# Expert-mixture kernel on one core: block features summed from undivided exponentials, the gate row broadcast from the selector itself

### What does this kernel compute?

```python
mask = x.sum(-1) != 0
scores = jnp.where(mask, jnp.einsum('bld,d->bl', x, aw), -jnp.inf)
p = jax.nn.softmax(scores, axis=-1)
feature = jnp.einsum('bl,bld->bd', p, x)
g_h = jax.nn.relu(jnp.einsum('bd,hdk->bhk', feature, gW1) + gb1)
gate = jax.nn.softmax(jnp.einsum('bhk,hke->bhe', g_h, gW2) + gb2, axis=-1)[jnp.arange(b), D]
h1 = jax.nn.relu((jnp.einsum('bd,edk->ebk', feature, eW1) + eb1[:, None]) * inv1[:, None] + bn1_b[:, None])
h2 = jax.nn.relu((jnp.einsum('ebk,eko->ebo', h1, eW2) + eb2[:, None]) * inv2[:, None] + bn2_b[:, None])
rep = jnp.einsum('be,ebo->bo', gate, h2)
out = jax.nn.softmax((jnp.einsum('bo,hoc->bhc', rep, hW) + hb)[jnp.arange(b), D], axis=-1)
```

### What was edited?

The probabilities are no longer divided. `softmax_norm` goes; PE turns the exponentials as soon as ACT has written them (`exp_ready`), and ACT's exponentials lose their accumulator output. Behind each x row in the ring stand four more columns, the first of them set to one at the start; the products over the second half of the features run over 385 columns, so that the last column of `feat_ps` collects the sum of the exponentials of each batch row. At the end of a block DVE takes the reciprocal of that column, and both copies to `rows` multiply by it. ACT's copy now waits for this reciprocal (`norm_ready`) where it waited for the products.

`pick_gate` and its 16 copies go; the product takes column q of `sel` itself, read with step 0 over 128 columns, as its stationary operand. The place of this product on PE is the same (after the second unit of the c panel). PE's first instruction also waits for `sel` and for the column of ones.

```diff
         ADD_SLOT = {unit_of(c, "c", q, 1) + 2: (c, q) for c in range(NCH) for q in range(E) if (c, q) != (NCH - 1, E - 1)}
-        PICK_SLOT = {unit_of(c, "c", q, 0): (c, q) for c in range(NCH) for q in range(E)}
+        GATE_SLOT = {unit_of(c, "c", q, 1): (c, q) for c in range(NCH) for q in range(E)}
...
-        xring = sb("xring", [P, RING_ROUNDS, CG, 2, DM])
+        xring = sb("xring", [P, RING_ROUNDS, CG, 2, DM + 4])
+        x_in = xring[:, :, :, :, 0:DM]
...
-        expsum = sb("expsum", [ROUND_TILES, 2])
-        recip = sb("recip", [ROUND_TILES, 2])
         prob = sb("prob", [P, 2, L])
+        norm = sb("norm", [P, 1])
...
-        sel = sb("sel", [P, E])
-        pick = sb("pick", [P, P], F32R)
+        sel = sb("sel", [P, E], F32R)
...
-                    sp.dma_start(xring[:, r % RING_ROUNDS, j, :, :],
+                    sp.dma_start(x_in[:, r % RING_ROUNDS, j, :, :],
                                  x_v[b, rb, :, j, :, :]).then_inc(x_loaded[r % RING_ROUNDS][j], 16)
...
                     last = nc.scalar.activation(prob[0:ROUND_TILES, h, :], soft_ps[0:ROUND_TILES, L * h:L * h + L], ACT.Exp,
-                                                bias=neg_max[:, r % 2, h:h + 1], accum_out=expsum[:, h:h + 1])
+                                                bias=neg_max[:, r % 2, h:h + 1])
                 last.then_inc(exp_ready, 1)
...
             def copy_rows(b):
-                act.wait_ge(feat_added, (b + 1) * BLOCK_ROUNDS)
-                nc.scalar.activation(rows[:, 0:DM // 2], feat_ps[:, 0, 0:DM // 2], ACT.Copy).then_inc(rows_a, 1)
+                act.wait_ge(norm_ready, b + 1)
+                nc.scalar.activation(rows[:, 0:DM // 2], feat_ps[:, 0, 0:DM // 2], ACT.Copy,
+                                     scale=norm[:, :]).then_inc(rows_a, 1)
...
+            nc.vector.memset(xring[:, :, :, :, DM:DM + 1], 1.0).then_inc(ones_set, 1)
...
-            def softmax_norm(r):
-                dve.wait_ge(exp_ready, r + 1)
-                nc.vector.reciprocal(recip[:, :], expsum[:, :]).then_inc(recip_ready, 1)
-                dve.wait_ge(recip_ready, r + 1)
-                nc.vector.tensor_tensor(prob[0:ROUND_TILES, :, :], prob[0:ROUND_TILES, :, :],
-                                        recip[:, :].unsqueeze(2).to_broadcast([ROUND_TILES, 2, L]),
-                                        ALU.mult).then_inc(prob_ready, 1)
-
             def copy_rows(b):
                 dve.wait_ge(feat_added, (b + 1) * BLOCK_ROUNDS)
-                nc.vector.tensor_copy(rows[:, DM // 2:DM], feat_ps[:, 1, 0:DM // 2]).then_inc(rows_b, 1)
+                if b:
+                    dve.wait_ge(rows_a, b)
+                nc.vector.reciprocal(norm[:, :], feat_ps[:, 1, DM // 2:DM // 2 + 1]).then_inc(norm_ready, 1)
+                dve.wait_ge(norm_ready, b + 1)
+                nc.vector.tensor_scalar(rows[:, DM // 2:DM], feat_ps[:, 1, 0:DM // 2], norm[:, :], None,
+                                        ALU.mult).then_inc(rows_b, 1)
...
-            def pick_gate(c, q):
-                n = E * c + q
-                if n:
-
-                    dve.wait_ge(gate_bc_ready, n)
-                nc.vector.tensor_copy(pick[:, :], sel[:, q:q + 1].to_broadcast([P, P])).then_inc(pick_ready, 1)
...
             def turn_probs(r):
-                pe.wait_ge(prob_ready, r + 1)
+                pe.wait_ge(exp_ready, r + 1)
...
-                            last = nc.tensor.matmul(feat_ps[32 * j:32 * j + 32, half, 0:DM // 2],
+                            last = nc.tensor.matmul(feat_ps[32 * j:32 * j + 32, half, 0:DM // 2 + half],
                                                     pwin[:, 2 * j + i, at:at + 32],
-                                                    xring[:, r % RING_ROUNDS, j, i, DM // 2 * half:DM // 2 * (half + 1)],
+                                                    xring[:, r % RING_ROUNDS, j, i,
+                                                          DM // 2 * half:DM // 2 * (half + 1) + half],
...
             def gate_broadcast(c, q):
                 n = E * c + q
-                pe.wait_ge(pick_ready, n + 1)
                 pe.wait_ge(gateT_ready, c + 1)
...
-                nc.tensor.matmul(gate_bc, pick[:, :], gateT[:, :], start=True, stop=True).then_inc(gate_bc_ready, 1)
+
+                nc.tensor.matmul(gate_bc, sel[:, q:q + 1].to_broadcast([P, P]), gateT[:, :], start=True, stop=True).then_inc(gate_bc_ready, 1)
```

More of the change, by code:

```diff
@@ L255, in rec_kernel @@
         exp_ready = sem("exp_ready")
-        recip_ready = sem("recip_ready")
-        prob_ready = sem("prob_ready")
+        ones_set = sem("ones_set")
+        norm_ready = sem("norm_ready")
         prob_turned = sem("prob_turned")
@@ L284, in rec_kernel @@
         gateT_ready = sem("gateT_ready")
-        pick_ready = sem("pick_ready")
         gate_bc_ready = sem("gate_bc_ready")
@@ L428, in sum_rows @@
                         act.wait_ge(mask_ready, r - 1)
-                    nc.scalar.activation(copy_out[:, t % 2, :], xring[:, r % RING_ROUNDS, j, i, :], ACT.Copy,
+                    nc.scalar.activation(copy_out[:, t % 2, :], x_in[:, r % RING_ROUNDS, j, i, :], ACT.Copy,
                                          accum_out=rowsum[:, r % 2, t:t + 1]).then_inc(summed, 1)
@@ L626, in score_tiles @@
                     nc.vector.tensor_tensor_reduce(
-                        out=prod_out[:, t % 2, :], in0=xring[:, r % RING_ROUNDS, j, i, :], in1=aw_bc[:, :], scale=1.0,
+                        out=prod_out[:, t % 2, :], in0=x_in[:, r % RING_ROUNDS, j, i, :], in1=aw_bc[:, :], scale=1.0,
                         scalar=0.0, op0=ALU.mult, op1=ALU.add, accum_out=score[:, r % 2, t:t + 1]).then_inc(scored, 1)
@@ L810, in _ @@
                 score_tiles(r, range(3, 5))
-                if r:
-                    softmax_norm(r - 1)
                 if r == BLOCK_ROUNDS + 1:
@@ L822, in _ @@
             softmax_max(FIRST_ROUNDS - 1)
-            softmax_norm(FIRST_ROUNDS - 1)
             split_lo(0)
@@ L844, in _ @@
                     softmax_max(r - 1)
-                if third == 2 and FIRST_ROUNDS < r <= ROUNDS:
-                    softmax_norm(r - 1)
                 split_lo(s + AHEAD)
@@ L863, in _ @@
                     head_norm(0)
-                if s in PICK_SLOT:
-                    pick_gate(*PICK_SLOT[s])
                 if s in ADD_SLOT:
@@ L1012, in _ @@
             pe.wait_ge(ident_ready, 1)
+            pe.wait_ge(preset, 1)
+            pe.wait_ge(ones_set, 1)
             turn_scores(0)
@@ L1037, in _ @@
                     head_logits(0)
-                if s - 1 in PICK_SLOT:
-                    gate_broadcast(*PICK_SLOT[s - 1])
+                if s in GATE_SLOT:
+                    gate_broadcast(*GATE_SLOT[s])
                 if third == 0 and FIRST_ROUNDS <= r - 2 < ROUNDS:
```

### Where does the old version spend its time?

How to read it: one execution, slowest core, us unless ns; L and a number is a source line. 1 busy time by engine, 2 the same in 40 slices (tenths; PEclk the granted TensorE clock), 3 DMA queues, 4 the chain that set the end, 5 groups by cost and what they waited for, 6 DMA issues and landing times.

```text
span 599.7 us, 11283 instructions
## 1 busy us (share of the span) xinstructions
PE 509.0 (85%) x4191; PEld 416.2 (69%) x4191; DVE 482.8 (81%) x961; ACT 455.3 (76%) x1007; POOL 81.3 (14%) x118
## 2 busy tenths in 40 slices
PE   0456555746999999999998989999999999999995
PEld 0111121212978787887777878889999999999995
DVE  6989999997899898888999999475376766667664
ACT  5989999996899888988999986555545665665651
POOL 0000000001112020210111111111211222221200
PEclk9987897698899999999999989999999999999998
DMA  8999999989999999999899944455555566566520
GB/s 315 400 364 402 401 401 401 389 337 385 405 392 395 386 391 394 385 385 354 326 346 347 334 118 155 123 182 157 175 160 155 172 190 193 166 191 187 170 81 0
DMA packets 52339, 168.05 MB, mean 280 GB/s; under 512 B 4797, under 2 KB 5041, under 8 KB 52285
## 3 DMA queue, kind: packets, MB, share of 16 engines
q1 hardware_dynamic: 36012, 100.88, 44.1%
q0 software_dynamic: 16128, 66.07, 33.6%
q10 hardware_dynamic: 144, 0.39, 0.2%
HBM read 167.32 MB, written 0.00 MB: 279 GB/s over the span
## 4 chain that ended last, share of the span: by engine, by line
PE 52%; DVE 23%; DMA 11%; issue 8%; ACT 4%; SPq 1%; ACTq 0%; DVEq 0%
DVE prod_out L626 15%; PE z_ps L875 14%; PE z_ps L876 14%; PE z_ps L877 14%; DMA xring<-in_r_x_dram 11%; PE feat_ps L937 4%; PE z_ps L906 4%; DVE wlo L614 3%; ACT copy_out L429 2%; ACT whi L414 2%; DVE h_hi L682 1%; DVE score L626 0%; SPq L355 0%; DVE h L702 0%; DVE feat_lo L661 0%
## 5 line engine op out<-in xcount | busy, mean ns | idle before, releaser
L626 DVE CUSTOM_DVE_ANT_0 prod_out<-xring,aw_bc 128x768 bf16<-128x768 f32 x256 | 233.2, 947 | 7.1 <-DMA xring<-in_r_x_dram 6.5
L429 ACT ACTIVATE copy_out<-xring 128x768 bf16<-128x768 f32 x256 | 212.6, 832 | 10.3 <-DMA xring<-in_r_x_dram 9.3
L875 PE MATMUL z_ps<-feat_hi,whi 128*128 128x256 f32 x720 | 207.3, 288 | 2.5 <-DVE feat_lo L661 1.2
L876 PE MATMUL z_ps<-feat_lo,whi 128*128 128x256 f32 x720 | 204.3, 284 | 0.0
L877 PE MATMUL z_ps<-feat_hi,wlo 128*128 128x256 f32 x720 | 204.2, 284 | 0.0
L614 DVE TENSOR_TENSOR wlo<-wraw,whi 128x1152 fp32r<-128x1152 f32 x106 | 143.4, 1353 | 74.5 <-ACT whi L414 73.0
L414 ACT ACTIVATE whi<-wraw 128x1152 fp32r<-128x1152 f32 x106 | 122.8, 1158 | 56.9 <-PE z_ps L877 56.1
L875 PEld LDWEIGHTS z_ps<-feat_hi,whi 128*128 128x128 f32 x720 | 139.0, 193 | 4.0 <-DVE feat_lo L661 1.6
L876 PEld LDWEIGHTS z_ps<-feat_lo,whi 128*128 128x128 f32 x720 | 138.8, 193 | 0.0
L877 PEld LDWEIGHTS z_ps<-feat_hi,wlo 128*128 128x128 f32 x720 | 138.7, 193 | 0.0
L937 PE MATMUL feat_ps<-xring,pwin 128*32 128x384 f32 x1024 | 108.4, 559 | 19.6 <-ACT pwin L447 19.6
(11 more groups left out here) (102 smaller groups left out, 325.9 us busy)
## 6 DMA issues: line engine op xcount, KB each, us to landing
xring<-in_r_x_dram SPq DMA_DIRECT2D x128, 768.0 KB, 8.1
wraw<-in_L_rec_eW_dram POOLq DMA_DIRECT2D x90, 576.0 KB, 4.5
wraw<-in_L_rec_gW_dram POOLq DMA_DIRECT2D x16, 576.0 KB, 4.2
w2raw<-in_L_rec_eW_dram POOLq DMA_DIRECT2D x6, 576.0 KB, 7.4
aw_bc<-in_L_rec_aw_dram ACTq DMA_DIRECT2D x1, 384.0 KB, 5.6
w2raw<-in_L_rec_gW_dram SPq DMA_DIRECT2D x1, 48.0 KB
h<-in_L_rec_eb_dram SPq DMA_DIRECT2D x1, 24.0 KB
h<-in_L_rec_bn_g_dram SPq DMA_DIRECT2D x1, 24.0 KB
```

The lines of the kernel that those rows point to most:

```text
L429: nc.scalar.activation(copy_out[:, t % 2, :], xring[:, r % RING_ROUNDS, j, i, :], ACT.Copy, accum_out=rowsum[:, r % 2, t:t + 1]).then_inc( ...
L626: nc.vector.tensor_tensor_reduce(out=prod_out[:, t % 2, :], in0=xring[:, r % RING_ROUNDS, j, i, :], in1=aw_bc[:, :], scale=1.0, scalar=0.0 ...
L875: nc.tensor.matmul(psum_tile, w_hi, a_hi, start=first, stop=False)
L876: nc.tensor.matmul(psum_tile, w_hi, a_lo, start=False, stop=False)
```

### How fast was the old version?

| | us |
|---|---|
| median of 3 runs | 601.56 |
| the profiled execution, its own time | 601.48 |
| its span, first to last instruction | 599.7 |
| PE busy (matmuls) | 509.0 |
| DVE busy | 482.8 |
| ACT busy | 455.3 |
| POOL busy | 81.3 |

### What was expected?

The x stream bounds the first 141 us; DVE gives the pace from 272.98 to 364.35 us. From 601.48, less 0.9 before 205 us and 3.83 at PE's turn, comes 596.8 us, range 593.0 to 600.5.

### Did it help?

Faster: a run takes 0.57% less time than it did.

The changed kernel takes **597.91 us** in the median of five runs (596.42 to 600.35) against 601.56 before: 0.9943 of its time, 95% interval 0.9916 to 0.997. Measured a second time it took 597.48 (six runs, 595.89 to 598.23), 0.994 (0.9927 to 0.9953). The forecast was 596.8 with a range of 593.0 to 600.5.

A forecast was written before the change was run, and what follows sets the result against it.

The forecast's parts named there:

- Before 205 us: Earlier start of products, shorter PE waits for ACT and the gate's division: 0.9 us, ends 0.3 and 2.2.
- the stretch: From DVE's taking the block at 272 us to PE's turn of round 30, DVE giving the pace; 92.99 before.
- DVE's work in the stretch: From 272.98 us on, six divisions and three selector copies go, one block copy grows: 2.58 us less.
- PE's turn behind DVE's place: In every second round PE turns no earlier than 0.37 us after the place of DVE's old division.
- waits of about 1 us for ACT's reads of z in every second round: Sign of being right, after 275 us: DVE still sets PE's pace, through a wait for a tile of z.
- the forecast's chain: Ahead of PE's turn: DVE's row maximum, ACT's exponentials and queue, PE's product, then PE's turn 2.30 us later.
- The clock: Fall of PE's granted clock behind the 2.06 us wait at 351.57, 1.49 us: expected gone, no further term.
- the 3.83: PE's turn that stood at 365.97 comes at 362.14, 3.83 us earlier, set from DVE's side.
- The second rival: The clock falls anyway at one of the waits left: 1.49 us back, 598.3; chance 0.20.
- the x stream: Rival: ring rows 3,088 bytes apart slow the stream up to 139.25 us, 1.39 us per cent; chance 0.06.
- the odd count: Rival: PE's products of 385 columns are slow; half as long again would give 610.3; chance 0.05.
- my own test: Sign of being wrong: products of x longer than 559 ns in the mean by more than a few.

The follow-up runs named there:

- second profile: The changed kernel with no edit, profiled with the second measurement: an execution of 597.23 us, median 597.48 us.
- the gate part alone: The kernel before with only the gate row taken from the selector itself, division per round kept: 600.52 us, 0.9992 of before.
- first profile: The changed kernel with no edit, profiled in the slowest of its first five executions: 600.35 us.
- the run of that name: The changed kernel with ACT's copies into the window matrix one tile earlier in third 0: 597.46 us, 0.9943 of before.
- the pair put back: The changed kernel with a reciprocal and multiplication of the removed sizes back on DVE in rounds 16 to 31, nobody waiting: 598.6 us, 0.996 of before.

### Why was the prediction right?

Against the second profile, term by term. That profile is of an execution close to the median, but it is one execution, and two of the terms depend on which one is taken.

**Before 205 us: 0.9 forecast, 0.86 measured** (the block's products end for DVE at 272.12 and no longer at 272.98). The parts: the first z product 0.32 earlier (0.5 forecast), PE's wait for ACT at 168 us 1.0 for 1.2 (0.2), the gate's wait 0.1 for 0.5 (0.2). What the forecast did not have is the spread. The start rests on the landing of x round 16, and over the profiles of the changed kernel and its edits with this order it lies between 150.31 and 153.89; with the gate part alone, where the division is still there, it came at 150.24. DVE takes the block between 272.08 and 275.78 in the eight profiles with undivided exponentials and this order, 272.62 or later in six of them, and at 272.98 and 273.18 in the two with the division. ACT's third tile of round 16, the one that waits for the second piece, starts at 146.15 and 145.82 in these two, and between 146.19 and 149.33 in the eight: the piece came earlier in none of them, so no gain ahead of it could be kept. The match of 0.86 is luck of the execution, and no run shows that the change is worth 0.9 us ahead of the stretch. In the prediction "ACT still waits for x round 16 at 146.15" was taken as a fixed time. The lower end of 0.3 for this term was too hopeful: the first profile began its products 2.59 us later than before. It came in at 600.35, just inside the range, because the stretch paid for it. (The forecast's own lower end, 595.3, does not come out of the 2.2 alone, which gives 595.45; the rest is the other half of the 0.30 for the exponentials, which the text does not say.)

**DVE's work in the stretch: 2.58 forecast, 2.46 measured.** Six divisions less, three copies less, one block copy dearer. The block copy with its reciprocal costs about 0.25 more (272.12 to the next tile at 272.86, against 272.98 to 273.46 before), where I took 0.18.

**PE's turn behind DVE's place: 0.37 forecast, 0.44 measured.** In the second profile DVE reaches the place of the old division at 361.04 (there its weight split follows now) and PE turns at 361.48. The wait goes by the engines that were named, DVE's maximum, then ACT's queue, then PE, but by a longer way that starts a round earlier. Second profile, ACT from the maximum on, and PE:

```profile
344.48 0.50 ACT L434 ACTIVATE prob<-soft_ps,neg_max 8x64 f32<-8x64 f32 x2 [1.12 <-DVE neg_max L641]
344.88 0.83 ACT L427 ACTIVATE copy_out<-xring 128x768 bf16<-128x768 f32 x1
...
348.42 0.99 ACT L464 ACTIVATE h<-z_ps,bias,scale 128x256 f32<-128x256 f32 x2
...
349.01 0.38 PE L858 MATMUL z_ps<-h_hi,whi 128*128 128x256 f32 x1 [0.87 <-ACT h L464]
...
351.65 0.35 ACT L445 ACTIVATE pwin<-soft_ps 64x8 f32<-64x8 f32 x2
...
352.05 1.18 PE L920 MATMUL feat_ps<-xring,pwin 128*32 128x384 f32 x12 [0.62 <-ACT pwin L445]
```

The pair of exponentials holds ACT for 0.40 us, without the reads of their accumulators; before it was 0.59 (303.93 to 304.52), so 0.19 went where I took 0.15. From 344.48 to 352 ACT has no idle time. The exponentials wait 1.12 us for DVE's maximum; behind them stand a tile, a weight split, two tiles, the read of z (PE waits 0.87), another split, the third read, a tile and the window copies (PE waits 0.62). So "waits of about 1 us for ACT's reads of z in every second round" was half right: one late queue is seen at two places. In the round of the turn itself PE waits for nothing: from 352.05 to 361.48 its products follow each other. So not the forecast's chain, from the maximum of the same round, set the turn, but the window copies behind the maximum of the round before. With these copies earlier (the run of that name) the forecast's chain shows itself: PE waits 0.31 for the read of z at 359.86 and turns 2.26 later, at 362.12, 0.30 behind DVE's place at 361.82. The stretch differs by 0.13, so the two chains are about equally long; that 0.44 came so near to 0.37 is in part luck.

That DVE is behind both was shown both ways: 1.59 us more on DVE gave 1.43 more, 0.9 us less a round gave 3.69 less.

**The clock.** The fall is gone, as forecast: the clock is full from 155.10 to 588.60 us in the second profile. It is a part of the 3.83, and the runs show how large a part. From DVE's maximum of round 30 to PE's turn it takes 365.97 - 360.25 = 5.72 us in the profile of before, and 361.48 - 356.93 = 4.55 now; but it takes 364.64 - 360.02 = 4.62 with the gate part alone, too, where the division is still there. In that run the clock fell at the other of the two waits, and what PE lost by it was idle time that it would have had anyway: its next such wait is 0.89, and no longer 2.06. The wait, and the clock share of 325 to 340 us:

```profile
323.31 0.33 PE L908 MATMUL soft_ps<-ident,prob 128*128 128x128 f32 x1 [2.06 <-DVE prob L647]
```
```profile
325.00:340.00 15.00, 15.00 (x128) 13.09 (x128) 14.87 (x30) 13.96 (x33) 2.81 (x4) 0.93 0.82 295
```

The profile of the kernel before with the block copied first says the same: the fall lies at the earlier wait, and 357.48 to 362.11 is 4.63. So of the gain of 3.63 in the stretch, 2.46 are DVE's work and 1.1 the fall that the profiled execution of before happened to have right ahead of that turn. Against a stretch of 91.89, with the fall at the earlier wait, the gain is 2.53. That the fall goes with the division is well borne out: each of the three profiles with the division has one at one of these waits, and in the nine without it the granted clock is at least 0.96 in every 6 us from 162 to 588 us. The forecast of 3.83 was made against that execution and held; the text's "this is no further term" hid that some 1.1 of it depends on where a fall lies.

**The second rival came true at another place.** It had the clock fall at one of the waits that stay. In the second profile it does, behind the wait of 1.06 us for the last sums, and PE's last products run at half clock. Second profile, 586 to 592 us, then that wait and the last two pairs of products of the second and of the first profile:

```profile
586.00:592.00 6.00, 2.95 (x17) 2.50 (x15) 3.32 (x13) 1.23 (x5) 0.00 (x0) 0.72 0.00 1
```
```profile
587.62 0.36 PE L968 MATMUL soft_ps<-hW_sb,rep 128*128 128x8 f32 x2 [1.06 <-DVE rep L708]
...
589.11 0.59 PE L968 MATMUL soft_ps<-hW_sb,rep 128*128 128x8 f32 x2
589.56 0.57 PE L968 MATMUL feat_ps<-hW_sb,rep 128*128 128x8 f32 x2
```
```profile
591.26 0.36 PE L968 MATMUL soft_ps<-hW_sb,rep 128*128 128x8 f32 x2 [1.06 <-DVE rep L708]
...
592.75 0.39 PE L968 MATMUL soft_ps<-hW_sb,rep 128*128 128x8 f32 x2 [0.17 <-DVE rep L708]
592.99 0.37 PE L968 MATMUL feat_ps<-hW_sb,rep 128*128 128x8 f32 x2
```

That gives 0.35 back, and not the rival's 1.49: 4.49 us at the turn are 4.14 at the last product. In the first profile the same wait is followed by no such loss. The Trainium skill, TensorE: Matmul & The Clock Gate, What's actually happening, has the windows run freely; two executions of one program with the same wait, one with and one without a loss, agree with that.

**The other rivals fell.** Round 16 goes out at 139.29 (first) and 138.25 us (second profile) against 139.25, so the x stream is no slower at 3,088 bytes from row to row; from 75 to 139 us a transfer of x takes 7.8 us from issue to landing in the median, in all three profiles. The Trainium skill, DMA: Bandwidth & Descriptors, How a descriptor splits into AXI transactions, if what it says of reads held for these writes, would have given an estimate of 4.2%, some 6 us; no such cost appears. And the odd count costs nothing. Products of x in the second profile, 205 to 385 us at full clock, by shape, and the loads of the selector column in the whole run (191 ns, 192 in the earlier trace rows):

```profile
L920 PE MATMUL feat_ps<-xring,pwin 128*32 128x384 f32 x208 | 21.9, 492 | 2.6 <-ACT pwin L445 2.6
L920 PE MATMUL feat_ps<-xring,pwin 128*32 128x385 f32 x208 | 21.6, 487 | 0.0
```
```profile
L945 PEld LDWEIGHTS turn_ps<-gateT,sel 128*128 128x128 f32 x16 | 3.1, 191 | 0.1
```

The mean over the whole first profile, 582 ns against 559, would have been read as a slower shape by my own test; it is the lower clock of the first 142 us (0.81 against 0.89 at 1 to 75, 0.80 against 0.84 at 75 to 142). From 205 to 385 us, at full clock, the first profile has 493 and 487 ns for the two shapes, where before it was 489.

The total: 0.86 + 3.63 - 0.35 = 4.14 us at the last product, 4.25 in the execution's time, 4.73 forecast. The forecast is 1.1 below the first median and 0.7 below the second. The mechanism was right, DVE's work sets the pace and its savings come out at PE; the size was helped by two terms, 0.86 and 1.1, that another pair of executions would give otherwise.

### What carries over to other kernels?

A wait in the table is a symptom: ask which engine has no idle time ahead of it, and cost the change by the work taken from that engine, since the waiting engine's time will come back under another name unless that work shrinks. Where the table shows a long wait behind in-order queues, look for an independent step that stands behind a transfer only by its place in the queue: moving the block copy three tiles forward gave nearly as much (3.0 to 3.4 us in the medians) as the whole change. And when a clock fall lies right ahead of the place you measure at, split it off as a term, for the next execution may have it elsewhere.

### What was not expected of the hardware?

The landing of the same pieces of x, counted from the round's first issue, differed by 1.9 us between two executions of one program (ACT waited for round 16's second piece until 149.33 us, 10.04 after that issue, in one, and until 146.42, 8.17 after it, in the other). A reciprocal of 0.15 and a product of 0.26 us hold DVE only 0.26 us together when the second does not wait for the first; with the wait between them the removed pair held it 0.39. So about a third of what the removed pair cost was, by this, the wait between its two instructions; the pair put back reads other data and writes bf16, and what that changes was not measured.
